# Local attention on row halves: makes, projections and value products dealt evenly over the pairs of steps

## The chip, the cores and the metric

One core of a Trainium2 chip runs the whole program. The metric is the device time of one execution in microseconds (us), the median of several runs.

## The reference

The program is a network of two layers on x of shape 8 x 512 x 256: an attention over a window of recurrent keys, a grouped attention with experts, a retention layer and a gated feed-forward layer, each added to x. The change touches the first one alone, the attention over recurrent keys and values. Cut to what matters:

```python
def _L0_attn_ref(X, w_G, b_G, w_K, w_V, w_Q, w_O, init_K_rec, init_V_rec):
    ...
    recK = jnp.concatenate([iK, nK], axis=2)      # n, E=4, 32 + t, 64
    recV = jnp.concatenate([iV, nV], axis=2)
    idx = 1 + jnp.arange(t_pad)[:, None] + jnp.arange(L)[None, :]   # L = 32
    uk = recK[:, :, idx]
    uv = recV[:, :, idx]
    Q = jnp.einsum('ntc,hdc->nhtd', Xp, w_Q)       # H = 8 heads of 64
    scores = jnp.einsum('nhtd,netld->nhtel', Q, uk) / jnp.float32(np.sqrt(DK))
    probs = jax.nn.softmax(scores.reshape(n, H, t_pad, E * L), axis=-1).reshape(scores.shape)
    Y = jnp.einsum('nhtel,netld->nthd', probs, uv).reshape(n, t_pad, H * DV)
    return (Y @ w_O)[:, :t]
...
x = x + _L0_attn_ref(_layernorm(x, axis=-1), ...)
```

## The kernel before

The stage is the function `window_attention`. A stage before it has left the recurrent keys and values in `Rec` (rows 0 to 63 keys, 64 to 127 values) and the normed x, turned, in DRAM. There are 8 sequences of 512 tokens, each a window of 8 **pairs**; a pair is two batches of 32 queries by 8 heads, one batch for each `i`, and a batch is two halves `u` of 16 queries. So there are 64 pairs, and the loops on all engines run over p, the pair. `p % IN_T` is the pair's place in its window, 0 to 7, called w here.

What happens to a pair:

- TensorE: `scores` (L720 a mask product for the edges, L726 the products of queries and keys, on 64 rows of the array each) into the one tile `psS`, which is free only when the exponentials of the pair before are done (`e_done`).
- VectorE: `maxima` (L846). ScalarE: `exponentials` (four at L814, with their sums). VectorE: `inverted` (L850). GpSimd: the scaling of each batch by 1/sum (L684).
- TensorE: `transposes` (L738, six) into two tiles `psP`, which VectorE copies (`turned`, L856) into `PT`.
- TensorE: `values` into `psO`: eight matmuls over all 128 rows (L750, the whole blocks of keys) and eight over 64 rows (L757, the half blocks). ScalarE copies the result to `YT` (`turned`, L823).
- TensorE: `project`, the output projection for two pairs at once, in two halves of two matmuls (L770) into `psZ`. VectorE adds it to x and takes the statistics (`add`, L861, L863).

Beside that runs the preparation of the next window, 13 **makes** (`make`, L701 and L705): eight products Q0 to Q7 of queries and five V0 to V4 that turn four blocks of values each (V4 one), all through the one bank `psB`, which ScalarE empties (`made`, L800 for Q, L804 for V) before the next make may start. An fp32 matmul of the program is two in the profile.

The order is written out by hand: each engine runs its own loop over p with waits on semaphores, so an engine does things strictly in the order of its loop. Before the change TensorE's loop body, for step p, is: `values(p - 3)`; on odd p the projection's second half; the make of the table `made_at` at key 2w; `scores(p)`; `transposes(p - 1)`; on even p the projection's first half; the make at key 2w + 1. ScalarE's is: `turned(p - 3)`; the copy of the make at key 2w; `exponentials(p)`; the copy of the make at key 2w + 1. The table puts no make at key 3 and none at keys 0 and 15:

```python
    made_at = {1: ("Q", 0), 2: ("Q", 1), 4: ("V", 0), 5: ("Q", 2), 6: ("Q", 3), 7: ("V", 1), 8: ("V", 2),
               9: ("Q", 4), 10: ("Q", 5), 11: ("V", 3), 12: ("V", 4), 13: ("Q", 6), 14: ("Q", 7)}
```

The last of the eight windows has nothing left to make. The transposed tokens `XS` of the next window are loaded by SyncE once all makes of a window are done (L671).

Of the kernel before, what the change touches and what calls it, by code (L numbers as in the profile page):

```python
# [613 lines left out]
def window_attention(k, w):  # L614
# [7 lines left out]
    EDGE = QUERIES * E0  # L622
    PAIRS = NB * NQ // 2
    IN_T = NQ // 2
    LAG = 5
    NV = (NQ + 1 + 3) // 4

    made_at = {1: ("Q", 0), 2: ("Q", 1), 4: ("V", 0), 5: ("Q", 2), 6: ("Q", 3), 7: ("V", 1), 8: ("V", 2),
               9: ("Q", 4), 10: ("Q", 5), 11: ("V", 3), 12: ("V", 4), 13: ("Q", 6), 14: ("Q", 7)}
    order = [made_at[q] for q in sorted(made_at)]  # L630
    MADE = len(order)
    assert MADE == H0 + NV and QB == L0 == 2 * QUERIES
    scale = 1.0 / 8.0
    with ExitStack() as ctx:
# [28 lines left out]
        def batches(p):  # L663

            return [(2 * p + i, i, 2 * (p % IN_T) + i) for i in range(2)]
# [22 lines left out]
        def _(pe):  # L688
# [52 lines left out]
            def values(p):  # L741
                pe.wait_ge(p_evac, 2 * p + 2)
                if p >= 1:
                    pe.wait_ge(y_evac, 2 * p)
                of = V[p // IN_T % 2]
                HG = P // 2
                for g, i, q in batches(p):
                    for u in range(2):
                        for hg in range(2):
                            pe.matmul(psO[hg * HG:(hg + 1) * HG, u, i * HG:(i + 1) * HG], of[:, q + u, :],  # L750
                                      PT[g % 4][:, 2 * u, hg * HG:(hg + 1) * HG], start=(i == 0), stop=False,
                                      skip_group_check=True)
                for g, i, q in batches(p):
                    for hg in range(2):
                        for u in range(2):
                            rows = slice(u * HG, (u + 1) * HG)
                            mm = pe.matmul(psO[hg * HG:(hg + 1) * HG, u, i * HG:(i + 1) * HG], of[rows, q + 1 - u, :],  # L757
                                           PT[g % 4][rows, 1, hg * HG:(hg + 1) * HG], start=False, stop=(i == 1),
                                           skip_group_check=True)
                mm.then_inc(o_ready, 1)  # L760

            def project(n, half):

                if half == 0:
                    pe.wait_ge(y_evac, 4 * n + 4)
                    if n >= 1:
                        pe.wait_ge(z_added, n)
                u = n % TS
                for c in (2 * half, 2 * half + 1):
                    mm = pe.matmul(psZ[:, 0:D], YT[:, c, u * P:(u + 1) * P], wo[:, c, :], start=(c == 0), stop=(c == 3))  # L770
                if half == 1:
                    mm.then_inc(z_ready, 1)

            for n in range(MADE):
                make(0, n, opening[n % len(opening)], len(opening))
            for p in range(PAIRS + LAG - 1):
                following = p // IN_T + 1
                if 0 <= p - 3 < PAIRS:
                    values(p - 3)
                if p >= LAG and p % 2 == 1:  # L780
                    project((p - LAG) // 2, 1)
                if following < NB and 2 * (p % IN_T) in made_at:
                    make(following, order.index(made_at[2 * (p % IN_T)]))
                if p < PAIRS:
                    scores(p)
                if 0 <= p - 1 < PAIRS:
                    transposes(p - 1)
                if p >= LAG - 1 and p % 2 == 0:
                    project((p - LAG + 1) // 2, 0)
                if following < NB and 2 * (p % IN_T) + 1 in made_at:  # L790
                    make(following, order.index(made_at[2 * (p % IN_T) + 1]))

        @block.scalar
        def _(act):

            def made(t, n, bank=psB):
                what, part = order[n]
                act.wait_ge(b_ready, t * MADE + n + 1)
                if what == "Q":
                    ins = nc.scalar.activation(QT[t % 2][:, :, part, :], bank[:, 0:T // 2].rearrange("d (b t) -> d b t", b=NQ),  # L800
                                               ACT.Copy, scale=scale)
                else:
                    n = min(4, NQ + 1 - 4 * part)
                    ins = nc.scalar.copy(V[t % 2][:, 4 * part:4 * part + n, :],  # L804
                                         bank[:, 0:n * P].rearrange("p (n c) -> p n c", c=P)[:, :, DK:P])
                ins.then_inc(b_evac, 1)

            def exponentials(p):
                act.wait_ge(m_ready, p + 1)
                for g, i, _ in batches(p):  # L810
                    if g >= 4:
                        act.wait_ge(p_ready, g - 3)
                    for u in range(2):
                        nc.scalar.activation(probs[:, g % 4, u, :], both[:, u, i, :], ACT.Exp, bias=nm[:, u, i:i + 1],  # L814
                                             accum_out=sums[:, g % 4, u:u + 1]).then_inc(e_done, 1)

            def turned(p):
                act.wait_ge(o_ready, p + 1)
                n = p // 2
                if n >= TS:  # L820
                    act.wait_ge(z_ready, n - TS + 1)
                for _, i, q in batches(p):
                    nc.scalar.copy(YT[:, :, q * QB:(q + 1) * QB].rearrange("p h (u t) -> p h u t", u=2),  # L823
                                   psO[:, :, i * P // 2:(i + 1) * P // 2].rearrange("p u (h t) -> p h u t", h=4)).then_inc(y_evac, 1)

            for n in range(MADE):
                made(0, n, opening[n % len(opening)])
            for p in range(PAIRS + 3):
                following = p // IN_T + 1
                if p >= 3:  # L830
                    turned(p - 3)
                if following < NB and 2 * (p % IN_T) in made_at:
                    made(following, order.index(made_at[2 * (p % IN_T)]))
                if p < PAIRS:
                    exponentials(p)
                if following < NB and 2 * (p % IN_T) + 1 in made_at:
                    made(following, order.index(made_at[2 * (p % IN_T) + 1]))

        @block.vector
        def _(dve):  # L840
# [21 lines left out]
                dve.wait_ge(x_added, n + 1)  # L862
                nc.vector.bn_stats(k.BST[:, n, :], x).then_inc(z_added, 1)  # L863

            for p in range(PAIRS + LAG - 1):
                if p < PAIRS:
                    maxima(p)
                for i in range(2):
                    if 0 <= p - 1 < PAIRS:
                        turned(2 * p - 2 + i)  # L870
                    if p < PAIRS:
                        inverted(2 * p + i)
                if p >= LAG and p % 2 == 1:
                    add((p - LAG) // 2)


def position_attention(k, expert_w):
# [1662 lines left out]
```

## Time and profile before

| | us |
|---|---|
| median of 3 runs | 1665.87 (1664.88 to 1667.81) |
| profiled execution | 1666.36 |
| its span | 1664.2 |
| TensorE busy, share of the span | 1535.7 (92%) |
| ScalarE, VectorE, GpSimd busy | 598.5, 931.5, 683.7 |
| the stage: first makes, first scores, last statistics | 222.5, 235.04, 573.79 |

In the timeline each line is a start time in us from the span's start, a duration, the engine, the source line, the operation with output <- inputs, the part of the array used as rows*columns, the shape, and in brackets how long the engine was idle before it and what ended that idle time. Durations of matmuls hold the way through the array, so their ends overlap the next start: costs are taken here from start to start.

### The profile page before, as it was taken

The page shows a single profiled execution, that of the slowest core. Times are in us where ns is not written, and L with a number is a line of the kernel's source. Part 1 is how long each engine was busy: PE and PEld are TensorE (multiplying, and loading weights), DVE is VectorE, ACT ScalarE, POOL GpSimd, SP SyncE. Part 2 cuts the span into 40 slices and gives each one's busy share as a digit, 9 for nine tenths or more (in the row PEclk, how much of TensorE's full clock was granted, in tenths as well). Part 3 has the DMA queues.
Part 4 walks back from the last instruction along what each step waited for, and adds up shares of the span by engine and source line. Part 5 has one row for each costly group of instructions (what it writes and reads, how often), then busy time and mean ns, then how long its engine had stood idle before and what let it go on. Part 6 is the DMA issues. An engine that isn't in the chain of part 4 may idle for free. (4 is left out here: it accounts for less than half of the span.)

```text
span 1664.2 us, 36504 instructions
## 1 busy us (share of the span) xinstructions
PE 1535.7 (92%) x13306; PEld 1273.8 (77%) x13306; DVE 931.5 (56%) x2222; ACT 598.5 (36%) x1806; POOL 683.7 (41%) x818
## 2 busy tenths in 40 slices
PE   8999979999999888788689999997999999999998
PEld 6777756666666646777589999985888888888887
DVE  6545524444445586995755455436565655556552
ACT  2333325444454465445611111112333333333331
POOL 3222213323333287993243333316445454544431
PEclk9999979999999989889689999999999999999999
DMA  7667621111110001021513222211000000000000
GB/s 197 125 130 123 114 47 28 28 28 28 28 28 1 18 1 51 23 77 55 186 60 125 73 71 71 75 53 33 21 29 22 25 28 19 28 19 28 23 8 14
DMA packets 91849, 89.02 MB, mean 53 GB/s; under 512 B 11760, under 2 KB 81520, under 8 KB 90960
## 3 DMA queue, kind: packets, MB, share of 16 engines
q1 hardware_dynamic: 70608, 53.96, 13.9%
q0 software_dynamic: 6480, 17.70, 3.8%
q10 hardware_dynamic: 14640, 15.72, 2.7%
q8 instruction: 79, 1.29, 0.3%
q14 instruction: 42, 0.34, 0.1%
HBM read 43.57 MB, written 22.02 MB: 39 GB/s over the span
## 5 line engine op out<-in xcount | busy, mean ns | idle before, releaser
L684 POOL TENSOR_TENSOR probs<-probs,rs 128x384 f32<-128x384 f32 x128 | 104.5, 827 | 235.0 <-DVE rs L850 234.9
L2054 PE MATMUL n_psS<-f_XT,wgu 128*128 128x128 f32 x1536 | 182.2, 275 | 0.9 <-ACT f_XT L2174 0.8
L2054 PEld LDWEIGHTS n_psS<-f_XT,wgu 128*128 128x128 f32 x1536 | 176.6, 192 | 1.7 <-ACT f_XT L2174 1.6
L814 ACT ACTIVATE probs<-psS,nm 128x192 f32<-128x192 f32 x256 | 104.3, 419 | 103.5 <-DVE nm L846 103.5
L1712 POOL DMA_INDIRECT XE<-token_rows,held x71 | 71.2, 1003 | 161.4 <-PE e_psX L1731 145.4
L846 DVE TENSOR_REDUCE nm<-psS 128x4 f32<-128x768 f32 x64 | 61.3, 958 | 132.7 <-PE psS L726 131.1
L1741 PE MATMUL e_psH<-e_XT,e_W 128*128 128x128 f32 x1136 | 133.0, 275 | 0.8 <-DVE e_W L1813 0.8
L1741 PEld LDWEIGHTS e_psH<-e_XT,e_W 128*128 128x128 f32 x1136 | 129.8, 192 | 1.0 <-DVE e_W L1813 1.0
L1751 PE MATMUL e_psY<-w_experts,e_HT 128*128 x568 | 128.4, 379 | 0.0
L457 PE MATMUL psKV<-wkv,XT 128*128 128x384 f32 (+1 forms) x384 | 120.5, 464 | 0.8 <-ACT XT L507 0.8
L1782 ACT ACTIVATE e_HT<-e_psH 128x512 f32<-128x512 f32 x71 | 42.3, 597 | 215.3 <-PE e_psH L1741 215.3
L1751 PEld LDWEIGHTS e_psY<-w_experts,e_HT 128*128 128x128 f32 x568 | 105.2, 190 | 12.9
L1813 DVE COPY e_W<-w_experts 128x1024 f32 x71 | 72.2, 1026 | 58.6 <-PE e_psH L1741 56.8
L2274 POOL TENSOR_TENSOR n_inv<-n_var,n_mhalves 128x16 f32<-128x16 f32 x32 | 95.8, 2993 | 20.1 <-DVE n_var L2396 20.0
L984 POOL TENSOR_TENSOR prodS<-w_experts 128x256 f32<-128x256 f32 x112 | 86.9, 806 | 28.2 <-ACT w_experts L1157 21.1
L457 PEld LDWEIGHTS psKV<-wkv,XT 128*128 128x128 f32 x384 | 71.4, 193 | 34.4 <-ACT XT L507 1.7
L2333 DVE TENSOR_TENSOR n_ST<-n_psS,causal 128x512 f32<-128x512 f32 x128 | 79.5, 683 | 23.1 <-PE n_psS L2013 23.1
L411 POOL TENSOR_TENSOR GB<-own,KD 128x512 f32<-128x512 f32 x32 | 34.1, 1065 | 140.9 <-DMA KD<-KV 140.9
L2124 PE MATMUL n_psQK<-wd,f_HT 128*128 128x256 f32 x384 | 88.4, 380 | 1.8 <-DVE f_HT L2354 1.3
L989 POOL TENSOR_TENSOR prodV<-a_PR,w_experts 128x256 f32<-128x256 f32 x112 | 74.8, 696 | 24.5 <-issue 22.5
L2124 PEld LDWEIGHTS n_psQK<-wd,f_HT 128*128 128x128 f32 x384 | 72.7, 190 | 12.0 <-DVE f_HT L2354 2.2
L466 PE MATMUL psC<-GB,KD 128*128 128x64 f32 x512 | 66.5, 287 | 8.5 <-POOL GB L411 8.5
(291 smaller groups left out, 3368.3 us busy)
## 6 DMA issues: line engine op xcount, KB each, us to landing
KD<-KV SPq DMA_DIRECT2D x256, 66.0 KB, 2.5
expert_out<-YE ACTq DMA_DIRECT2D x35, 256.0 KB, 2.2
w_experts<-in_w ACTq DMA_DIRECT2D x10, 512.0 KB, 4.2
K<-Rec SPq DMA_DIRECT2D x8, 544.0 KB, 6.3
X<-in_x SPq DMA_DIRECT2D x8, 512.0 KB, 7.1
x_turned<-XT SPq DMA_DIRECT2D x32, 128.0 KB, 2.3
XS<-x_turned SPq DMA_DIRECT2D x8, 512.0 KB, 4.7
token_rows<-o_XN SPq DMA_DIRECT2D x32, 128.0 KB, 1.7
```

Of the source, the lines that this page charges most:

```text
L457: mm = pe.matmul(psKV[n][:, 0:last - h0 * P], XT[:, c.u, h, :], wkv[:, h, h0 * P:last], start=(h == 0), stop=(h == KC - 1))
L684: nc.gpsimd.tensor_tensor(probs[:, g % 4, :, :], probs[:, g % 4, :, :], bc(rs[:, g % 4, :].unsqueeze(2), [P, 2, KEYS]), ALU.mult).then_inc ...
L814: nc.scalar.activation(probs[:, g % 4, u, :], both[:, u, i, :], ACT.Exp, bias=nm[:, u, i:i + 1], accum_out=sums[:, g % 4, u:u + 1]).then_i ...
L984: return eng.tensor_tensor(fwd(dst), q, bc(kk, [P, NKV, QG, HD]), ALU.mult)
L989: return eng.tensor_tensor(fwd(dst), bc(p, [P, NKV, QG, HD]), bc(v, [P, NKV, QG, HD]), ALU.mult)
L1741: mm = pe.matmul(psH[g % 2][j][:, m, :], W1[:, j, kc, m * P:(m + 1) * P], XT[:, g % 2, kc, j * P:(j + 1) * P], start=(m == 0 and kc == 0), ...
L1751: mm = pe.matmul(psY[g % 2][:, j, :], HT[:, g % 2, j, m, :], w2[:, m * D:(m + 1) * D], start=(j == 0 and m == 0), stop=(j == tiles(g)[-1] ...
L1813: nc.vector.tensor_copy(W1[:, j, :, :].rearrange("p k n -> p (k n)"), w[:, bass.ds(expert(g * 2 + j), 1), 0:KC * FE].rearrange("p a n -> p ...
L2054: mm = pe.matmul(bank[:, m * P:(m + 1) * P], wgu[:, h, f:f + P], FT[:, h, :], start=(m == 0 and h == 0), stop=(m == HALF - 1 and h == KC - ...
L2124: mm = pe.matmul(psY, HT[:, m, :], wd[:, m, :], start=(m == 0), stop=(m == M - 1))
L2274: nc.gpsimd.tensor_tensor(inv[:, :], var[:, :], mhalves[:, :], ALU.pow).then_inc(inverse_done, 1)
L2333: nc.vector.tensor_tensor(ST[:, r, :, :, :].rearrange("p c a t -> p (c a) t"), psS[r][:, :].rearrange("p (n t) -> p n t", t=P), bc(causal[ ...
```

## The change

TensorE's loop body becomes: `scores(p)`; a make of the table `early`; `transposes(p - 1)`; one half of a projection, the first on even p and the second on odd p; `values(p - 2)`; a make of the table `late`. In `values` the half blocks come first and the whole blocks after them. Each w from 0 to 6 has a late make, which is a Q, and each w from 1 to 6 an early one, Q1 at w = 1 and V0 to V4 from w = 2; w = 7 has none. ScalarE copies the early make ahead of the exponentials of its pair and the late make behind them. VectorE's loop does the same work in the same order as before.

```diff
@@ window_attention
     EDGE = QUERIES * E0
     PAIRS = NB * NQ // 2
     IN_T = NQ // 2
-    LAG = 5
     NV = (NQ + 1 + 3) // 4
 
-    made_at = {1: ("Q", 0), 2: ("Q", 1), 4: ("V", 0), 5: ("Q", 2), 6: ("Q", 3), 7: ("V", 1), 8: ("V", 2),
-               9: ("Q", 4), 10: ("Q", 5), 11: ("V", 3), 12: ("V", 4), 13: ("Q", 6), 14: ("Q", 7)}
-    order = [made_at[q] for q in sorted(made_at)]
+    early = {1: ("Q", 1), 2: ("V", 0), 3: ("V", 1), 4: ("V", 2), 5: ("V", 3), 6: ("V", 4)}
+    late = {0: ("Q", 0), 1: ("Q", 2), 2: ("Q", 3), 3: ("Q", 4), 4: ("Q", 5), 5: ("Q", 6), 6: ("Q", 7)}
+    order = [at[w] for w in range(IN_T) for at in (early, late) if w in at]
     MADE = len(order)
     assert MADE == H0 + NV and QB == L0 == 2 * QUERIES
     scale = 1.0 / 8.0
...
                 of = V[p // IN_T % 2]
                 HG = P // 2
                 for g, i, q in batches(p):
-                    for u in range(2):
-                        for hg in range(2):
-                            pe.matmul(psO[hg * HG:(hg + 1) * HG, u, i * HG:(i + 1) * HG], of[:, q + u, :],
-                                      PT[g % 4][:, 2 * u, hg * HG:(hg + 1) * HG], start=(i == 0), stop=False,
-                                      skip_group_check=True)
-                for g, i, q in batches(p):
                     for hg in range(2):
                         for u in range(2):
                             rows = slice(u * HG, (u + 1) * HG)
-                            mm = pe.matmul(psO[hg * HG:(hg + 1) * HG, u, i * HG:(i + 1) * HG], of[rows, q + 1 - u, :],
-                                           PT[g % 4][rows, 1, hg * HG:(hg + 1) * HG], start=False, stop=(i == 1),
+                            pe.matmul(psO[hg * HG:(hg + 1) * HG, u, i * HG:(i + 1) * HG], of[rows, q + 1 - u, :],
+                                      PT[g % 4][rows, 1, hg * HG:(hg + 1) * HG], start=(i == 0), stop=False,
+                                      skip_group_check=True)
+                for g, i, q in batches(p):
+                    for u in range(2):
+                        for hg in range(2):
+                            mm = pe.matmul(psO[hg * HG:(hg + 1) * HG, u, i * HG:(i + 1) * HG], of[:, q + u, :],
+                                           PT[g % 4][:, 2 * u, hg * HG:(hg + 1) * HG], start=False, stop=(i == 1),
                                            skip_group_check=True)
                 mm.then_inc(o_ready, 1)
 
...
 
             for n in range(MADE):
                 make(0, n, opening[n % len(opening)], len(opening))
-            for p in range(PAIRS + LAG - 1):
-                following = p // IN_T + 1
-                if 0 <= p - 3 < PAIRS:
-                    values(p - 3)
-                if p >= LAG and p % 2 == 1:
-                    project((p - LAG) // 2, 1)
-                if following < NB and 2 * (p % IN_T) in made_at:
-                    make(following, order.index(made_at[2 * (p % IN_T)]))
+            for p in range(PAIRS + 4):
+                following, at = p // IN_T + 1, p % IN_T
                 if p < PAIRS:
                     scores(p)
-                if 0 <= p - 1 < PAIRS:
+                if following < NB and at in early:
+                    make(following, order.index(early[at]))
+                if 1 <= p <= PAIRS:
                     transposes(p - 1)
-                if p >= LAG - 1 and p % 2 == 0:
-                    project((p - LAG + 1) // 2, 0)
-                if following < NB and 2 * (p % IN_T) + 1 in made_at:
-                    make(following, order.index(made_at[2 * (p % IN_T) + 1]))
+                if p >= 4:
+                    project(p // 2 - 2, p % 2)
+                if 2 <= p < PAIRS + 2:
+                    values(p - 2)
+                if following < NB and at in late:
+                    make(following, order.index(late[at]))
 
         @block.scalar
         def _(act):
...
             for n in range(MADE):
                 made(0, n, opening[n % len(opening)])
             for p in range(PAIRS + 3):
-                following = p // IN_T + 1
+                following, at = p // IN_T + 1, p % IN_T
                 if p >= 3:
                     turned(p - 3)
-                if following < NB and 2 * (p % IN_T) in made_at:
-                    made(following, order.index(made_at[2 * (p % IN_T)]))
+                if following < NB and at in early:
+                    made(following, order.index(early[at]))
                 if p < PAIRS:
                     exponentials(p)
-                if following < NB and 2 * (p % IN_T) + 1 in made_at:
-                    made(following, order.index(made_at[2 * (p % IN_T) + 1]))
+                if following < NB and at in late:
+                    made(following, order.index(late[at]))
 
         @block.vector
         def _(dve):
...
                 dve.wait_ge(x_added, n + 1)
                 nc.vector.bn_stats(k.BST[:, n, :], x).then_inc(z_added, 1)
 
-            for p in range(PAIRS + LAG - 1):
+            for p in range(PAIRS + 4):
                 if p < PAIRS:
                     maxima(p)
                 for i in range(2):
-                    if 0 <= p - 1 < PAIRS:
+                    if 1 <= p <= PAIRS:
                         turned(2 * p - 2 + i)
                     if p < PAIRS:
                         inverted(2 * p + i)
-                if p >= LAG and p % 2 == 1:
-                    add((p - LAG) // 2)
+                if p >= 5 and p % 2 == 1:
+                    add((p - 5) // 2)
 
 
 def position_attention(k, expert_w):
```

TensorE in the second window, before, from behind the scores of w = 1 to ahead of the scores of w = 3; the L720 row opens the scores of w = 2 (psB holds makes, psO value products, psZ projections, psP transposes, psS scores):

```order
L738 MATMUL psP<-ident,probs 128x128 x6
L750 MATMUL psO<-PT,V 64x64 x8
L757 MATMUL psO<-PT,V 64x64 x8
L705 MATMUL psB<-ident,Rec 128x128 x4
L720 MATMUL psS<-hidden,query 128x2x2x64 x2
...
L738 MATMUL psP<-ident,probs 128x128 x6
L770 MATMUL psZ<-wo,YT 128x256 x2
L701 MATMUL psB<-XS,wq 64x256 x4
L750 MATMUL psO<-PT,V 64x64 x8
L757 MATMUL psO<-PT,V 64x64 x8
L770 MATMUL psZ<-wo,YT 128x256 x2
L701 MATMUL psB<-XS,wq 64x256 x4
```

The first four rows are what lies between two pairs' scores when no projection falls there, the last seven what lies there when both halves do, with two makes.

The same engine and place of the changed kernel, from the scores of w = 2 to ahead of those of w = 3 (source lines are one smaller there, and L750 are now the half blocks, L756 the whole ones):

```order
L719 MATMUL psS<-hidden,query 128x2x2x64 x2
...
L704 MATMUL psB<-ident,Rec 128x128 x4
L737 MATMUL psP<-ident,probs 128x128 x6
L769 MATMUL psZ<-wo,YT 128x256 x2
L750 MATMUL psO<-PT,V 64x64 x8
L756 MATMUL psO<-PT,V 64x64 x8
L700 MATMUL psB<-XS,wq 64x256 x4
```

One half of a projection, one early and one late make now lie between the scores of any two pairs with w from 2 to 6, where before they came two and two or not at all.

ScalarE, the same window, before: two exponentials with what lies between them, for w = 0 to w = 2:

```order
L814 ACTIVATE probs,sums<-psS,nm 128x192 x4
L800 ACTIVATE QT<-psB 128x16x16
L823 COPY YT<-psO 128x4x32 x2
L800 ACTIVATE QT<-psB 128x16x16
L814 ACTIVATE probs,sums<-psS,nm 128x192 x4
L823 COPY YT<-psO 128x4x32 x2
L804 COPY V<-psB 128x256
L814 ACTIVATE probs,sums<-psS,nm 128x192 x4
```

And of the changed kernel, from the exponentials of w = 1 to those of w = 2 (its lines are three smaller):

```order
L811 ACTIVATE probs,sums<-psS,nm 128x192 x4
L797 ACTIVATE QT<-psB 128x16x16
L820 COPY YT<-psO 128x4x32 x2
L801 COPY V<-psB 128x256
L811 ACTIVATE probs,sums<-psS,nm 128x192 x4
```

Before, one gap holds two copies of makes around the copies of value products and the next one copy behind them; now each gap holds the late copy, the value copies and the early copy, in that order.

## Rows read from the trace of the kernel before

**Rows 1.** Busy by stretch: PE, PEld, DVE, ACT, POOL (instructions), PEclk, DMA share, GB/s.

```profile
222.00:235.00 13.00, 12.04 (x81) 7.19 (x81) 0.04 (x1) 4.68 (x13) 0.64 (x2) 0.81 0.00 1
...
445.40:487.80 42.40, 39.22 (x499) 28.62 (x501) 20.77 (x50) 21.15 (x94) 13.05 (x17) 1.00 0.10 26
...
560.00:575.00 15.00, 11.34 (x135) 8.37 (x134) 5.74 (x13) 3.21 (x15) 1.69 (x3) 0.89 0.00 0
```

**Rows 2.** Waits of PE, 275 to 530 us: total us, times, longest us.

```profile
PE psB L705 <- ACT V L804: 10.0, 12, 0.8
PE psS L720 <- ACT probs L814: 9.1, 12, 1.1
```

**Rows 3.** Timeline of PE, two steps, w = 4 and part of w = 5.

```profile
339.44 0.28 PE L720 MATMUL psS<-hidden,query 64*128 64x256 bf16 x2
...
340.30 0.87 PE L738 MATMUL psP<-ident,probs 128*128 128x128 f32 x6
341.01 1.03 PE L770 MATMUL psZ<-wo,YT 128*128 128x256 f32 x4
341.97 1.08 PE L701 MATMUL psB<-XS,wq 128*64 128x256 f32 x8
342.89 0.63 PE L750 MATMUL psO<-PT,V 128*64 128x64 f32 x16
343.45 0.46 PE L757 MATMUL psO<-PT,V 64*64 64x64 f32 x16
343.84 1.13 PE L770 MATMUL psZ<-wo,YT 128*128 128x256 f32 x4
344.90 1.08 PE L701 MATMUL psB<-XS,wq 128*64 128x256 f32 x8
345.92 0.28 PE L720 MATMUL psS<-hidden,query 64*128 64x256 bf16 x2
...
347.50 0.60 PE L705 MATMUL psB<-ident,Rec 128*128 128x128 f32 x4
348.03 0.69 PE L750 MATMUL psO<-PT,V 128*64 128x64 f32 x16
```

**Rows 4.** Timeline of all engines, one pair without a projection (w = 1).

```profile
494.25 0.28 PE L720 MATMUL psS<-hidden,query 64*128 64x256 bf16 x2
...
495.23 0.96 DVE L846 TENSOR_REDUCE nm<-psS 128x4 f32<-128x768 f32 x1 [3.59 <-PE psS L726]
...
496.22 0.42 ACT L814 ACTIVATE probs<-psS,nm 128x192 f32<-128x192 f32 x1 [1.48 <-DVE nm L846]
...
497.42 1.63 POOL L684 TENSOR_TENSOR probs<-probs,rs 128x384 f32<-128x384 f32 x2 [4.87 <-DVE rs L850]
...
498.00 0.28 PE L720 MATMUL psS<-hidden,query 64*128 64x256 bf16 x2 [0.42 <-ACT probs L814]
```

**Rows 5.** Groups by line: busy us, mean ns, idle before.

```profile
L750 PEld LDWEIGHTS psO<-PT,V 128*64 128x64 f32 x1024 | 37.8, 139 | 11.4 <-issue 6.2 <-DVE PT L856 1.3
...
L757 PEld LDWEIGHTS psO<-PT,V 64*64 64x64 f32 x1024 | 20.8, 134 | 4.4
L823 ACT COPY YT<-psO 128x128 f32<-128x128 f32 x128 | 28.4, 282 | 19.3 <-PE psO L757 19.3
L800 ACT ACTIVATE QT<-psB 128x256 f32<-128x256 f32 x60 | 23.1, 384 | 60.6 <-PE psB L701 60.6
```

**Rows 6.** Timeline of PE, first make for the second window, and that window's start.

```profile
238.63 1.08 PE L701 MATMUL psB<-XS,wq 128*64 128x256 f32 x8 [2.65 <-DMA XS<-x_turned]
...
275.69 0.28 PE L720 MATMUL psS<-hidden,query 64*128 64x256 bf16 x2 [1.09 <-ACT probs L814]
```

**Rows 7.** Timeline: last window, last pair's scores, the next stage's first load.

```profile
530.17 0.28 PE L720 MATMUL psS<-hidden,query 64*128 64x256 bf16 x2 [1.09 <-ACT probs L814]
...
559.86 0.28 PE L720 MATMUL psS<-hidden,query 64*128 64x256 bf16 x2
...
574.49 0.39 SPq L993 DMA_DIRECT2D wqkv<-in_qkv  x1
```

## The prediction

> **What bounds the kernel now.** I read the busy table by stretch first. In the stage of the change TensorE is busy 39.22 of 42.40 us per window, at a granted clock of 1.00, the full 2.4 GHz; VectorE, ScalarE and GpSimd are busy half of the time or less [rows 1]. So TensorE's order sets the end, and what can be won is the time in which it stands still.
>
> The waits come next: over six windows TensorE waits 10.0 us for ScalarE to empty `psB` and 9.1 us for the exponentials, 19.1 us or 3.2 per window [rows 2]. The windows are alike, (530.17 - 275.69) / 6 = 42.41 us each [rows 6, 7].
>
> Then the timeline of TensorE. A step with both halves of a projection and two makes takes 345.92 - 339.44 = 6.48 us [rows 3], one without a projection 498.00 - 494.25 = 3.75 us, 0.42 of it waiting [rows 4]. The short step shows the other limit, the softmax chain: scores start; maxima 0.98 us later; exponentials 1.97 us after the scores' start; the next scores 1.78 us after that. With one `psS`, no step can be shorter than 3.75. Four long and four short steps make a window: the long ones are bound by TensorE's work, the short ones by the chain, with the work of a projection and a make too little beside it.
>
> **The change, part by part.** It adds and removes no matmul, copy or DMA; it deals TensorE's work into steps that are nearly equal, and it changes which operations stand next to each other.
>
> *Unit costs,* start to start [rows 3]: scores 0.86 (339.44 to 340.30); six transposes 0.71; half a projection 0.96; a Q make 0.92 ahead of whole blocks, 1.02 ahead of scores; whole blocks 0.56; half blocks 0.39; a V make 0.53. Where the next operation uses another part of the array (128*128, 128*64, 64*64, 64*128 in the rows) some time is added: 1.02 against 0.92 for Q; 0.53 against four sixths of 0.71, which is 0.47, for V; 1.06 against 0.96 for the half projection that follows half blocks. So a change of shape costs 0.06 to 0.10.
>
> *The new steps.* w = 0: scores 0.86, transposes 0.71 (the projection behind them has the same shape), half projection 0.96, half blocks 0.39, whole blocks 0.56, Q 1.02: 4.50. No row shows half blocks behind a projection and ahead of whole blocks. The 0.10 that the projection pays behind half blocks is the upper bound of what the whole blocks pay there, nothing the lower; I take 0.05, half way, since the nearest row has weights of twice the columns. That gives 4.55. For w = 2 to 5 the V make adds 0.47, as transposes of the same shape follow it: 5.02. For w = 1 the make is Q1, 0.92 and a change of shape: 5.57. For w = 6, V4 is one transpose, 0.12: 4.67. For w = 7 there is no make, 4.55 - 1.02 = 3.53, which is less than the chain: 3.75. The window is 4.55 + 5.57 + 4 x 5.02 + 4.67 + 3.75 = 38.62, so 42.41 - 38.62 = 3.79 is won, 22.7 in six windows.
>
> A check from the other side: waits of 3.2 per window go. Changes of shape fall from 43 to 33 (before: six in each long step, five in each short one, one fewer at w = 7, where half blocks meet scores with no make between; after: four in each step and one more for Q1), 0.8 at 0.08 each. The chain at w = 7 takes 0.2 back. That is 3.8 too.
>
> *What could hold the steps up.* ScalarE copies the late make (384 ns), then value products (two of 282 ns), then the early make, then takes the exponentials [rows 5]. The late make ends about where the next scores start, so the first three copies are over 0.95 us into the step. The early V make starts at 0.86 and runs 0.60 [rows 3], so its copy ends near 1.9, and the exponentials start at 1.97 anyway: cost nothing, covered by the maxima. Q1 runs 1.08, its copy ends near 2.4 and the chain of that step grows to 2.4 + 1.78 = 4.2, under its 5.57. If all the copies came one after another only from 1.97 on, the chain would be 1.97 + 0.38 + 0.56 + 0.38 + 1.78 = 5.07, still only 0.05 above a V step. `psB` is emptied 0.45 into the step for the early make at 0.86, and near 1.9 for the late make at some 4. The transposes need GpSimd's scaling: it ends at 497.42 + 1.63 = 499.05, 1.05 us after the scores start at 498.00 [rows 4]; the first three transposes start at 0.86 and need only its first half, the other three at 1.21. The margin is 0.16 in the tight steps and larger behind an early make. The projection waits for value copies that end at 0.95, and stands at 1.6 or later. VectorE has the same list. SyncE's load of the next window's tokens is released by Q7, now at the end of w = 6, and first used a step and 3.5 us later, 7.3 us; before the second window such a load is what the first make at 238.63 waits for [rows 6].
>
> *First window.* That load is as before, so Q0 at 238.63 stays and pair 1 starts at 238.63 + 1.02 = 239.65 [rows 3, 6]. Step 1 has no values yet and follows the chain with Q1, 4.2: 243.85. Steps 2 and 3 have no projection: 0.86 + 0.47 + 0.80 + 0.44 + 0.56 + 1.02 = 4.15 each: 252.15. Then 2 x 5.02, 4.67 and 3.75: the second window starts at 270.61 instead of 275.69: 5.1 won. The 13 makes ahead of it are the same in another order over four banks: nothing, or 0.5 either way.
>
> *Last window.* Nothing is made, and each step has 3.53 of work, under the chain. Seven steps took 559.86 - 530.17 = 29.69 [rows 7] and take 7 x 3.75 = 26.25: 3.4 won.
>
> *The tail,* from the last scores to the next stage's first load at 574.49 [rows 7], keeps its order, since the last transposes wait for the scaling as before. Its granted clock was 0.89, with 11.34 us of TensorE work [rows 1]: 0 to 1.2 can come back if less idling ahead of it keeps the clock up. I take 0.4. The next stage's loads are issued after the stage's end, so it moves along.
>
> Sum: 22.7 + 5.1 + 3.4 + 0.4 = 31.6 us. The profiled execution of 1666.36 becomes 1634.8; the median of the runs, 1665.87, stands 0.5 lower and becomes 1634.3.
>
> **Bounds.** At best the half blocks cost 0.39 and the whole ones 0.50, having no change of shape behind them: 0.11 less in seven steps, 37.85 per window, 27.4 in six; with 5.6, 3.4 and 1.2 that is 37.6: 1628.3. At worst of this case the whole 0.10 is paid, 38.97 per window, 20.6; with 4.7, 3.0 and nothing 28.3: 1637.6.
>
> **Rivals.**
>
> *A. The shapes cost more than they save.* Each step now has half blocks between a projection and whole blocks, so weights of 64 rows have to follow 128 rows and the other way round. If at both places one load lies open, a step pays the loads' 139 and 134 ns [rows 5] beside 0.39 and 0.56: 1.22 instead of 1.00, 0.22 more. A window is 40.2, six win 13.5, the first window 4.0, the last 3.4 (3.75 of work meets the chain), the tail 0.2: 21.1, so 1644.8. For it speaks the 1.06 against 0.96; against it, that sixteen loads of 139 ns in the whole blocks fit into 0.56 us [rows 3, 5], so loads do run beside products on the same rows. The Trainium skill's "TensorE: Matmul & The Clock Gate", Part 3, "The mechanism", says that a weight load overlaps matmuls in flight only when its row group is another one; by that rule the time is this rival's, by the rows the forecast's, and the whole blocks in this trace do not follow it. Chance 0.14.
>
> *B. Slower: the clock.* TensorE without pauses might be granted less than 1.00. Some 290 us of its work lie in the changed stage (32 in the first window, 6 x 38.4, 28 in the last). The 31.6 are used up when 290 x (1/c - 1) = 31.6, at c = 0.90. At 0.81, as between 222 and 235 us [rows 1], it costs 68, and the time is near 1702. Against it: the 0.81 follows an idle stretch, and six windows with 92% busy ran at 1.00. Chance 0.04.
>
> *C. No change: the time comes back.* What ends earlier waits later, at something that doesn't move with the stage: 1665.9. Against it: the first load of the next stage follows the stage's last statistics [rows 7]. Chance 0.04.
>
> **How the numbers follow.** The forecast has 0.78. A measurement of this kernel can tell 0.2%, 3.3 us, from no change. The forecast and A are faster: 0.92; C is the same, 0.04; B slower, 0.04. The range goes from 1629 (the best bounds hardly all meet) to 1644, which takes in the forecast's worst and most of the way to A; B, C and the far part of A are left out.
>
> **What would show it.** Right: windows of 38 to 39.5 us from scores to scores, V steps near 5.0, Q1's near 5.6, w = 7 and the whole last window 3.75; no wait of TensorE on the copies of makes, and one on exponentials at each window's end alone; granted clock 1.00. Wrong in a term: half blocks or whole blocks that take 0.15 longer each (A). Wrong in the main: scores that wait for exponentials in every step, with exponentials that start much later than 2 us after the scores, or transposes that wait for GpSimd.

## The result and the profile after

The changed kernel takes 1628.38 us (median of 4, 1626.48 to 1632.04), the kernel before 1666.64 on the same chip: a ratio of 0.9774, interval 0.9752 to 0.9796. It is 38.3 us faster, where 31.6 were forecast, and 0.6 us under the range.

The profiled execution, 1632.04 us, is the slowest of the four. Its trace answers to rows 1, 2, 6 and 7 as follows. Busy time by stretch: one whole window, the last window, the tail (columns as in [rows 1]):

```profile
309.49:347.08 37.59, 37.36 (x498) 27.61 (x498) 21.00 (x50) 21.10 (x95) 13.06 (x17) 1.00 0.12 31
497.45:523.72 26.27, 25.29 (x366) 19.62 (x367) 18.46 (x44) 14.72 (x71) 11.35 (x15) 1.00 0.01 2
523.72:536.78 13.06, 10.64 (x138) 7.92 (x138) 5.88 (x14) 3.32 (x16) 2.68 (x4) 1.00 0.00 1
```

All waits of TensorE from the second to the last window's start, six windows:

```profile
PE psS L719 <- ACT probs L811: 1.4, 6, 0.2
```

Where 19.1 us of waits stood [rows 2], 1.4 are left, one of 0.2 at each window's end, and TensorE works 37.36 of 37.59 us, at a clock of 1.00. The work itself has shrunk too, though no matmul went: a window without its waits took 42.41 - 3.2 = 39.2.

One V step (w = 2) in the timeline of TensorE, the counterpart of [rows 3]:

```profile
319.32 0.28 PE L719 MATMUL psS<-hidden,query 64*128 64x256 bf16 x2
...
320.19 0.66 PE L704 MATMUL psB<-ident,Rec 128*128 128x128 f32 x4
320.68 0.82 PE L737 MATMUL psP<-ident,probs 128*128 128x128 f32 x6
321.34 1.03 PE L769 MATMUL psZ<-wo,YT 128*128 128x256 f32 x4
322.30 0.46 PE L750 MATMUL psO<-PT,V 64*64 64x64 f32 x16
322.69 0.69 PE L756 MATMUL psO<-PT,V 128*64 128x64 f32 x16
323.20 1.04 PE L700 MATMUL psB<-XS,wq 128*64 128x256 f32 x8
324.17 0.28 PE L719 MATMUL psS<-hidden,query 64*128 64x256 bf16 x2
```

From start to start: scores 0.87, V 0.49, transposes 0.66, projection 0.96, half blocks 0.39, whole blocks 0.51, Q 0.97: 4.85 us, where 5.02 were forecast. ScalarE in the same step:

```profile
319.44 0.38 ACT L797 ACTIVATE QT<-psB 128x256 f32<-128x256 f32 x1 [1.55 <-PE psB L700]
319.72 0.43 ACT L820 COPY YT<-psO 128x128 f32<-128x128 f32 x2
320.88 0.37 ACT L801 COPY V<-psB 128x256 f32<-128x256 f32 x1 [0.73 <-PE psB L704]
321.30 0.42 ACT L811 ACTIVATE probs<-psS,nm 128x192 f32<-128x192 f32 x1
```

Late copy, value copies, early copy, and the exponentials 1.98 us after the scores' start: the early copy costs nothing there.

Where the 34.2 us between the two spans lie (us, start to start in the two traces):

| stretch | before | after | won | forecast |
|---|---|---|---|---|
| start to the first make | 222.52 | 223.70 | -1.2 | 0 |
| first make to first scores | 12.52 | 13.52 | -1.0 | 0 |
| first window | 40.65 | 34.67 | 6.0 | 5.1 |
| six windows | 254.48 | 225.56 | 28.9 | 22.7 |
| last window, seven steps | 29.69 | 26.27 | 3.4 | 3.4 |
| last scores to the next stage's load | 14.63 | 13.06 | 1.6 | 0.4 |
| the rest of the kernel | 1089.71 | 1093.22 | -3.5 | 0 |

The first and the last stretch are not touched by the change. Over the twelve traces of this study the last one lies between 1087.3 and 1093.9, with no order among the kernels that explains it: an execution's own scatter, up to 6.6 us between two traces, which hides a change of a few us in a comparison of two total times. So the experiments are read by the stretches of the stage. Windows from the second one on, the last seven steps and the changed order's tail repeat within 0.1 us. The stretch ahead of the first scores and the first window do not: in the first window TensorE waits 2.5 to 2.8 us for tokens in the first step, and the second step then ran at a granted clock of 0.64 to 0.78 in e2, e3, e5, e6 and e8 and at 1.00 in the seven other traces, 5.51 us in e6 against 4.05 in the changed kernel for the same work.

### The profile page after: what moved, and what is told of

The parts are those of the page before. It is cut to its first block and busy times, and to the rows that moved or that the text cites. A ratio compares the mean times of both kernels' runs of the same rounds, so it can differ in the third digit from the quotient of the medians.

```text
span 1630.0 us, 36504 instructions
## 1 busy us (share of the span) xinstructions
PE 1523.1 (93%) x13306; PEld 1265.1 (78%) x13306; DVE 930.9 (57%) x2222; ACT 598.3 (37%) x1806; POOL 684.7 (42%) x818
## 3 DMA queue, kind: packets, MB, share of 16 engines
q8 instruction: 79, 1.29, 0.3%
```

## The experiments

The theory at the start: TensorE's work sets the windows, and a change of array shape between neighbours costs 0.06 to 0.10 us. The miss of 6.2 us lay in the six windows, so either the value products' new order, or the even dealing, or the place of the copies had to be worth more than was counted. Four kernels take them apart, and six more runs test what they showed. In brackets behind a time stands its ratio to the kernel before, run beside it, with the 95% interval.

**e1: whole blocks first again.** In the changed kernel's `values`:

```diff
                 for g, i, q in batches(p):
-                    for hg in range(2):
-                        for u in range(2):
-                            rows = slice(u * HG, (u + 1) * HG)
-                            pe.matmul(psO[hg * HG:(hg + 1) * HG, u, i * HG:(i + 1) * HG], of[rows, q + 1 - u, :],
...
                 for g, i, q in batches(p):
-                    for u in range(2):
-                        for hg in range(2):
-                            mm = pe.matmul(psO[hg * HG:(hg + 1) * HG, u, i * HG:(i + 1) * HG], of[:, q + u, :],
+                    for hg in range(2):
+                        for u in range(2):
+                            rows = slice(u * HG, (u + 1) * HG)
+                            mm = pe.matmul(psO[hg * HG:(hg + 1) * HG, u, i * HG:(i + 1) * HG], of[rows, q + 1 - u, :],
...
```

The first loop takes the lines of the second one before, as in the kernel before.

> The changed kernel with the whole blocks ahead of the half blocks again, nothing else. Theory (TensorE's work sets the windows, and every change of array shape between neighbours costs 0.06 to 0.10 us, once): seven steps of a window get a fifth change (half blocks to Q make), so a window of 37.60 us becomes 38.0 to 38.3, a V step of 4.85 becomes 4.91 to 4.95, the kernel 3 to 5 us longer than the changed one. Rival 1 (half blocks first save much more, as weight loads of the half blocks hide behind the projection): a window of 38.6 or more, over 7 us longer. Rival 2 (the order inside the value products is worth nothing, the even dealing is all): 37.60 and no difference.

Measured: a window of 38.63, a V step of 5.00, 1634.18 us (0.9820, 0.9799 to 0.9842). The change without the order of the blocks gives most of the gain (42.41 to 38.63), and that order 1.04 a window, 0.15 in each of seven steps. That number is the one that rival 1 named, not the theory's; rival 1's reason is not borne out, as the half blocks take 0.39 in both orders. Its timeline shows where the 0.15 lies:

```profile
328.86 0.69 PE L749 MATMUL psO<-PT,V 128*64 128x64 f32 x16
329.47 0.46 PE L756 MATMUL psO<-PT,V 64*64 64x64 f32 x16
329.86 1.08 PE L700 MATMUL psB<-XS,wq 128*64 128x256 f32 x8
330.88 0.28 PE L719 MATMUL psS<-hidden,query 64*128 64x256 bf16 x2
```

Whole blocks take 0.61 instead of 0.51, as another shape follows them; the half blocks the same 0.39; Q 1.02 instead of 0.97, as another shape precedes it. So a change costs 0.10 at its front and 0.05 behind it, 0.15 together. Whether that price holds for changes in general, or for the half blocks alone, e4 to e6 had to tell.

**e2: the early copy behind the exponentials.**

```diff
                 if p >= 3:
                     turned(p - 3)
+                if p < PAIRS:
+                    exponentials(p)
                 if following < NB and at in early:
                     made(following, order.index(early[at]))
-                if p < PAIRS:
-                    exponentials(p)
                 if following < NB and at in late:
                     made(following, order.index(late[at]))
```

> The changed kernel with the copy of the early make behind the exponentials on ScalarE, TensorE's order unchanged. Theory: the late make waits for that copy, which now comes after the exponentials, 3.7 us into the step, so it starts near 4.15 instead of 3.88 in a V step: steps of w = 2 to 5 take 5.15 instead of 4.85, w = 6 about 5.0 instead of 4.52, w = 1 stays 5.42; a window 39.1 to 39.4 instead of 37.60, the kernel 10 to 13 us longer than the changed one, with TensorE waiting for copies of V again. Rival (the copies' place does not matter, since TensorE has enough other work ahead of the late make): 37.60 and no difference.

Measured: a window of 38.67, V steps of 5.03, w = 6 4.87, 1639.44 us (0.9830, 0.9812 to 0.9849). The windows lose 1.1 where 1.5 to 1.8 were expected: the copy of V starts 3.58 us into the step, not 3.7. All engines, the end of the step of w = 2 that starts at 324.20:

```profile
327.57 0.69 PE L756 MATMUL psO<-PT,V 128*64 128x64 f32 x16
...
327.78 0.38 ACT L801 COPY V<-psB 128x256 f32<-128x256 f32 x1
...
328.22 1.08 PE L700 MATMUL psB<-XS,wq 128*64 128x256 f32 x8
...
329.23 0.28 PE L719 MATMUL psS<-hidden,query 64*128 64x256 bf16 x2
```

The late make starts when the copy ends (328.16), 0.14 later than the 0.51 of the whole blocks would let it. In the first window, where steps have less work, all steps of w = 2 to 5 become 5.03 long, and the window 39.12 instead of 34.67. Of these 4.5 us the steps of w = 2 to 6 hold 2.8, more than any window behind it loses (1.1); the other 1.6 are the step of w = 1, at a granted clock of 0.70, and how much of them is the copies' place is not shown.

**e3: both halves of a projection in the odd steps.**

```diff
-                if p >= 4:
-                    project(p // 2 - 2, p % 2)
+                if p >= 5 and p % 2 == 1:
+                    project((p - 5) // 2, 0)
+                    project((p - 5) // 2, 1)
```

> The changed kernel with both halves of a projection in the odd steps, none in the even ones, all else as there. Theory (steps need not be equal, only each longer than the softmax chain of 3.75): w = 2 and 4 take 3.9, w = 3 and 5 take 5.8, their sum is unchanged; w = 0 and 6 fall to the chain, which costs 0.2 to 0.5 a window: 37.7 to 38.1. The last window alternates between 3.75 and 4.4 to 4.5, 2 us longer. The kernel is 3 to 5 us longer than the changed one. Rival (the even dealing of the projection is itself what frees the window): a window back near 40 or more, 15 us longer or more.

Measured: windows of 37.59, as in the changed kernel, where 37.7 to 38.1 were expected, with steps of 3.75, 6.29, 3.98, 5.71, 3.98, 5.71, 3.75 and 4.41; the last window's seven steps 28.23 instead of 26.27; 1629.89 us (0.9779, 0.9763 to 0.9795). Equal steps are worth nothing by themselves; work no shorter than the chain's 3.75 is what counts. The wait at w = 7 is gone, as both halves of the projection now stand there, which pays for w = 0 and w = 6, where the chain sets the step. The even dealing of the projection earns the last window's 2.0 us alone.

**e4: Q makes early, V makes late.**

```diff
-    early = {1: ("Q", 1), 2: ("V", 0), 3: ("V", 1), 4: ("V", 2), 5: ("V", 3), 6: ("V", 4)}
-    late = {0: ("Q", 0), 1: ("Q", 2), 2: ("Q", 3), 3: ("Q", 4), 4: ("Q", 5), 5: ("Q", 6), 6: ("Q", 7)}
+    early = {1: ("Q", 1), 2: ("Q", 3), 3: ("Q", 4), 4: ("Q", 5), 5: ("Q", 6), 6: ("Q", 7)}
+    late = {0: ("Q", 0), 1: ("Q", 2), 2: ("V", 0), 3: ("V", 1), 4: ("V", 2), 5: ("V", 3), 6: ("V", 4)}
```

> The changed kernel with Q makes (128 rows by 64 columns) as the early ones and V makes (128 by 128) as the late ones from w = 2 on. The work is the same. Theory: steps of w = 2 to 6 get two more changes of shape each (scores, Q, transposes; whole blocks, V, scores), 0.12 to 0.20 a step, 0.6 to 1.0 a window: 38.2 to 38.6 instead of 37.60, the kernel 4 to 7 us longer than the changed one; the exponentials start about 0.4 later in these steps and that costs nothing. Rival 1 (no cost for a change of shape): 37.60. Rival 2 (exponentials that start later do cost): over 0.3 us a step, 39 or more a window, TensorE waiting for exponentials in every step.

Measured: a window of 39.09, V steps of 5.15, 1639.82 us (0.9846, 0.9830 to 0.9863). Ten changes of shape more, 1.50 us more where 0.6 to 1.0 were expected: 0.15 each, with no half blocks among what was moved. TensorE waits 1.4 us for exponentials, as in the changed kernel, so rival 2 is out although the exponentials start later. Two of its rows' intervals show the price again: a V make ahead of scores, and a Q make between scores and transposes.

```profile
326.47 0.66 PE L704 MATMUL psB<-ident,Rec 128*128 128x128 f32 x4
327.06 0.28 PE L719 MATMUL psS<-hidden,query 64*128 64x256 bf16 x2
...
327.92 1.08 PE L700 MATMUL psB<-XS,wq 128*64 128x256 f32 x8
328.94 0.88 PE L737 MATMUL psP<-ident,probs 128*128 128x128 f32 x6
```

V takes 0.59 instead of 0.49 and Q 1.02 instead of 0.97, half of the 0.30.

**e5: half blocks first in the kernel before.** The same edit of `values` as in the change, and nothing else of it.

> The kernel before with half blocks ahead of whole blocks, nothing else. Theory (each change of array shape between neighbours costs 0.15 us, 0.10 at its front and 0.05 behind it): in the old order a Q make stands ahead of the value products and a projection or a V make behind them, so the long steps get one change more (Q, half, whole, projection), the short ones none: four steps a window 0.15 longer, 43.0 instead of 42.41, the kernel 4 us longer than before. Rival (half blocks first are cheaper by themselves, by hidden weight loads): windows shorter than 42.41, by up to 0.15 in each of eight steps.

Measured: 43.02 a window, long steps 6.63 to 6.64 instead of 6.48, short ones unchanged; 1670.99 us (1.0023, 1.0008 to 1.0038; 10 runs). Half blocks first are a loss in the old order and a gain in the new one, as the count of changes says, and the number was expected ahead of the run. This trace also has the old order's tail, from the last scores to the next stage's load:

```profile
565.89:578.97 13.08, 9.78 (x135) 7.27 (x134) 5.74 (x13) 2.91 (x14) 1.83 (x3) 1.00 0.00 0
```

13.08 us at a clock of 1.00, against 14.63 at 0.88 in the one execution of the kernel before. The eleven traces other than that one, in both orders, have tails of 13.06 to 13.10. So the 1.6 us of the tail in the table above are that execution's clock, and not shown to be the change's.

**e6: the late make between whole and half blocks.** `values` keeps the whole blocks; the half blocks become a function of their own behind the late make:

```diff
                 if following < NB and at in late:
                     make(following, order.index(late[at]))
+                if 2 <= p < PAIRS + 2:
+                    halves(p - 2)
```

> The changed kernel with the value products taken apart: whole blocks, then the late make, then half blocks right ahead of the next scores. Four changes of shape a step, as many as in the changed kernel (projection, whole, without change Q, half, scores). Theory (a change costs 0.15 whichever two shapes meet, columns alone too): a window of 37.6 and a V step of 4.85, as in the changed kernel. Rival (64 rows by 64 columns ahead of 64 rows by 128 is no change that costs): 0.10 to 0.15 less in each of seven steps, 36.5 to 36.9 a window, 5 to 8 us less in all.

Measured: 37.59 a window, V steps of 4.85, 1628.04 us (0.9769, 0.9730 to 0.9807). Another order with as many changes takes the same time. (The first window's 36.21 holds the slow second step named above.)

**e8: Q7 at w = 7.**

```diff
+    early = {1: ("V", 0), 2: ("V", 1), 3: ("V", 2), 4: ("V", 3), 5: ("V", 4), 7: ("Q", 7)}
+    late = {0: ("Q", 0), 1: ("Q", 1), 2: ("Q", 2), 3: ("Q", 3), 4: ("Q", 4), 5: ("Q", 5), 6: ("Q", 6)}
```

> The changed kernel with V0 to V4 as early makes of w = 1 to 5 and Q7 as the early make of w = 7, Q0 to Q6 late. The last step of a window, which waits for the softmax chain, gets work; Q1 with its extra change goes from w = 1. Theory: w = 1 falls from 5.42 to 4.85, w = 5 to 4.52, w = 6 to 4.41, w = 7 grows from 3.84 to 4.6: a window of 37.3 instead of 37.60, without a wait for exponentials, 2 us less in all. Rival (the next window's scores or Q0 wait: for Q7's copy, or for the tokens that are loaded later): w = 0 or w = 7 longer by over 0.3, nothing gained or a loss.

Measured: 37.29 a window, steps of 4.42, 4.84, 4.85, 4.85, 4.85, 4.52, 4.41 and 4.56, no wait left; 1627.26 us (0.9754, 0.9719 to 0.9789). The changes are as many as in the changed kernel; the gain is the wait at w = 7. The first window, 35.50, is 0.8 longer than the changed kernel's, but its step of w = 1 took 4.70 at a granted clock of 0.64, and e10 takes 3.75 for the same makes at 1.00: the loss is not the edit's.

**e9: the first makes in the old order,** as a list of its own for the first window.

> The changed kernel with the first window's thirteen makes in the order of the kernel before (Q0, Q1, V0, ...), all else as there. The stretch from the first make to the first scores took 12.52 us before and 13.0 to 13.5 in the kernels with other orders. Theory: three Q makes at half the clock instead of two make the difference, so 12.5 again. Rival (the time at which the clock rises differs between executions): 13.0 to 13.5 here too, or a value between.

Measured: 12.47 us from the first make to the first scores; 1625.72 us (0.9748, 0.9705 to 0.9792; two runs). The changed kernel has Q as its third make, still near half of the clock (0.52 granted from 227.14 to 229.00):

```profile
227.14 1.93 PE L700 MATMUL psO<-XS,wq 128*64 128x256 f32 x8
229.00 0.66 PE L704 MATMUL psO<-ident,Rec 128*128 128x128 f32 x4
```

and e9 a V make there:

```profile
223.72 1.03 PE L706 MATMUL psO<-ident,Rec 128*128 128x128 f32 x4
224.68 1.08 PE L702 MATMUL psO<-XS,wq 128*64 128x256 f32 x8
```

The third make takes 1.86 us in the one and 0.96 in the other, and the Q behind it runs at the full clock. The rival holds in part: the clock rises at different times, so that the third Q took only 1.42 us in e6. But the two groups stay apart: four traces with the old order take 12.24 to 12.52 us to the first scores, the six with the changed one 13.01 to 13.52.

**e10 and e11: both together, and the changed kernel beside it.**

> The makes of e8_q_at_end (Q7 as the early make of w = 7) and the first window's order of e9_opening together. Theory: windows of 37.3, 12.5 us from the first make to the first scores, a tail of 13.07; against the changed kernel 0.3 in each of six windows, 1.0 ahead of them, and what the first window gives or loses (0.8 lost in e8_q_at_end, none in e9_opening): 2 to 3 us less. Rival (the two stand in each other's way in the first window, where Q1 waits for the tokens): 1 us or less.

> The changed kernel once more, beside the other. Theory: windows of 37.6 and a tail of 13.07 in this execution too, as the tail's 14.63 of the kernel before was one execution's clock and not the old order, whose tail was 13.08 in e5_half_first_alone; 13.0 to 13.5 from the first make to the first scores. Rival (the tail depends on the order): a tail that stays 13.07 here and 14.6 in other executions of the old order.

Measured: e10 1621.67 us (0.9734, 0.9714 to 0.9754), e11 1628.33 (0.9778, 0.9759 to 0.9796), five runs each. From the first make to the next stage's load e10 takes 309.94 and e11 312.58: 2.6 us less, as expected, with windows of 37.29 and 37.59, 12.24 and 13.21 ahead of the first scores, and tails of 13.07 and 13.06. The rest of the difference between the medians lies outside the stage in the traces (1087.33 against 1092.15 behind it), and nothing here shows that it belongs to the edit. e10 has the lowest median of the study.

| kernel | window | changes of shape in it | first window | last seven steps |
|---|---|---|---|---|
| before | 42.41 | 43 | 40.65 | 29.69 |
| changed | 37.59 | 33 | 34.67 | 26.27 |
| e1 whole first | 38.63 | 40 | 35.40 | 26.26 |
| e2 copies behind | 38.67 | 33 | 39.12 | 26.27 |
| e3 projection together | 37.59 | 33 | 35.88 | 28.23 |
| e4 makes swapped | 39.09 | 43 | 36.32 | 26.27 |
| e5 half first, old order | 43.02 | 47 | 42.38 | 29.69 |
| e6 make between | 37.59 | 33 | 36.21 | 26.24 |
| e8 Q7 at the end | 37.29 | 33 | 35.50 | 26.28 |
| e9 old opening | 37.59 | 33 | 34.68 | 26.26 |
| e10 both | 37.29 | 33 | 34.59 | 26.28 |
| e11 changed, again | 37.59 | 33 | 34.53 | 26.24 |

First windows of e2, e3, e5, e6 and e8 hold the second step at the lower clock.

## Why the prediction missed

*The step that failed is the price of a change of shape,* under the unit costs: 0.06 to 0.10 us, read as 1.02 against 0.92 for Q and 0.53 against 0.47 for V. It is 0.15: 7 changes cost 1.04 in e1, 10 cost 1.50 in e4, 4 cost 0.61 in e5. Each comparison of two rows held one end of a change only. The make of 0.92 already paid the 0.05 of the projection ahead of it, and the 0.71 of the transposes, taken for a price without a change, paid the same for the scores ahead: behind a V make they take 0.66. Ten changes less are worth 1.5 a window, not 0.8. One pair costs more: a half projection behind value blocks takes 1.06 against 0.96 [rows 3], 0.10 in the interval behind, and e5 has the same 1.06.

In the sum the terms that were too long are transposes (0.71, measured 0.66 behind a V make), half blocks (0.44, 0.39), whole blocks (0.56, 0.51) and Q (1.02, 0.97), 0.14 to 0.17 in each of seven steps, with 0.09 given back at w = 7: 38.62 against 37.59, 6.2 us in six windows. The first window's 6.0 instead of 5.1 is mostly the same error; 0.15 of it is Q1's step, where the chain took 4.05 and not 4.2.

The check from the other side agreed with 3.79 because it took the same 0.08. With 0.15 it reads 3.2 + 1.5, less 0.2 at w = 7: 4.5, against 4.8 measured. Most of the 0.3 between is found when waits are taken start to start too: half blocks take 1.29 ahead of a waiting V make, twice, and 1.55 at w = 7, against 0.39; a V make ahead of waiting scores 1.08 against 0.59. That is 3.45 a window, with 0.30 left after the change at w = 7, and four half projections paid 0.05 more each: 3.45 + 1.5 + 0.2 - 0.3 = 4.85.

*The range* ended at 1629, though the best bounds gave 1628.3: it stopped short of them because they would hardly all meet. The best window there was 37.85, and 37.59 was measured: only the value products had a bound, while the transposes and Q stood in the sum with a price that was half paid already, so the miss was larger than any bound allowed for. That the total ended only 0.6 under the range is in part luck, as 1.0 us was lost ahead of the first scores.

*What held.* The waits go, all but one at each window's end; the step of the softmax chain is 3.75 in the last window and 3.84 at w = 7 (3.75 taken, though the kernel before has 3.84 there too); the early copy is covered by the maxima (1.98 against 1.97); Q1's step is set by TensorE (5.42) and not by the chain; the last window's 3.4. TensorE's clock stayed at 1.00 with 99% busy, so rival B did not come, nor C: the next stage's load moved along, 0.70 us after the last statistics as before.

*Rival A.* Half blocks between a projection and whole blocks take 0.39, and whole blocks 0.51, less than before: the 0.22 a step that the rival added did not come. Its idea fits the price itself, though. Weight loads (PEld) and products (PE) in the step above:

```profile
320.57 0.69 PEld L737 LDWEIGHTS psP<-ident,probs 128*128 128x128 f32 x6
320.68 0.82 PE L737 MATMUL psP<-ident,probs 128*128 128x128 f32 x6
...
322.69 0.55 PEld L756 LDWEIGHTS psO<-PT,V 128*64 128x64 f32 x16
322.69 0.69 PE L756 MATMUL psO<-PT,V 128*64 128x64 f32 x16
323.15 0.64 PEld L700 LDWEIGHTS psB<-XS,wq 128*64 128x64 f32 x8
323.20 1.04 PE L700 MATMUL psB<-XS,wq 128*64 128x256 f32 x8
```

Where the shape stays, the first load starts 0.11 us (V make to transposes) or 0.05 us (whole blocks to Q) ahead of its product, while the products before are running; where it changes (half to whole blocks) load and product start together. In the six windows every change at which TensorE does not wait looks like this, so a load is not taken ahead across a change in this trace; how much of the 0.15 is that load is not shown. By the rule of the Trainium skill's "TensorE: Matmul & The Clock Gate", Part 3, "The mechanism", that weights load beside matmuls of another row group only, no load would run beside the whole blocks' own products; the trace does not agree, as their sixteen loads and sixteen products, all on the same 128 rows, lie over the same 0.5 us. The Trainium skill's "TensorEngine Tiling (Array Packing)", "Tiling Modes", says that changing the tiling mode drains the engine. The trace agrees in that a change costs about 0.15 us, also where columns alone change (128*128 to 128*64 in e4); the draining itself is not seen in it.

*Terms taken as nothing.* The first makes' order cost 1.0 us (0.5 was the bound) between these two traces; between the two groups of e9 it is 0.5 to 1.3. The tail's 0.4 was an assumption about the clock; 1.6 came, but e5 has the short tail with the old order, so none of it is shown to belong to the change.

## What to carry to other kernels

Where one engine's fixed order feeds a chain with one buffer, no step may hold less work than the chain takes; beyond that, equal steps earn nothing (e3). Then count how often neighbours on TensorE use different parts of the array, and order the operations so that equal shapes meet; whether an operation should come first or last depends on its neighbours (e1 and e5 have opposite signs for one edit). When such a price is read from a trace, compare an operation with none, one and two unlike neighbours: a difference of two rows may hold only half of it.

## What was not expected of the hardware

A change of the part of the array that is used costs 0.15 us (e1, e4, e5), split over the two operations around it: about 0.10 in the interval of the one ahead, 0.05 in that of the one behind. The sums fit with 64*64, 64*128, 128*64 and 128*128 among what met, and with columns alone changing; the one pair that stands out is the half projection behind value blocks, with 0.10 behind. At such a change the first weight load starts with its product and not ahead of it (both at 322.69).

The stage's first makes run at half of TensorE's clock (0.50 granted from 223.70 to 227.14; two Q in 1.7 us each, against 0.92 to 1.02 later), so what stands third there matters: 1.86 us for a Q, 0.96 for a V.

In five of the twelve traces the clock fell again in the first window: after a wait of 2.7 us in the first step, e6's next step ran at 0.69 granted and took 5.51 us instead of 4.05, while the changed kernel, after a wait of 2.65 us, kept 1.00.
